# Token embedding, light and routed attention and a recurrent feed-forward part: the light phase written out, its routing work placed by tiles

## The edit

The layer norm of the light attention no longer takes statistics of its own: from the mean m and variance v of the embedded row it works out both factors, since the first norm leaves mean 0 and variance v/(v+eps); the second norm then scales the first one by sqrt(v+eps)/sqrt(v(1+eps)+eps^2). The first tile of tokens is prepared alone and the other three of its batch after it; VectorE adds the bias for the first two batches. The input loads come in another order, with a semaphore of their own for the token numbers and for what the first projections need. No loop is left in the light phase: each of the 64 tiles is written out, and the extra work is placed by tile: batches 2 to 15 in tiles 0 to 17, the largest score in tile 18, the descent in 19 to 38, the search in 39 to 53 (two bits in each), the selection in 54 to 57, the lists in 58, the positions in 59. In the descent a one-element exponential follows each logarithm. The masks are read where they lie and are no longer copied to `edge`.

```diff
+            def dve_add(dve, n, par, k):
+                dve.wait_ge(gathered[par][k], 16)
+                nc.vector.tensor_tensor(hres[:, n * EB + k, :], raw[:, par, k, :], tokb, ALU.add).then_inc(added, 1)
             def dve_stats(dve, n):
-                if tail(n):
-                    nc.vector.memset(carry[:, 2:3], 0.0).then_inc(var_ready, 1)
-                    return
                 dve.wait_ge(added, n * EB + EB)
-                nc.vector.memset(carry[:, 3:4], 0.0)
                 for k in range(EB):
-                    i = nc.vector.bn_stats(stats1[:, k, :], hres[:, bass.ds(n * EB + k, 1), :].rearrange("p a d -> p (a d)"))
+                    i = nc.vector.bn_stats(stats1[:, k, :], hres[:, n * EB + k, :])
                 i.then_inc(stats1_in, 1)
-                dve.wait_ge(stats1_in, n + 1)
-                nc.vector.memset(carry[:, 4:5], 0.0)
+                dve.wait_ge(stats1_in, n)
                 for k in range(EB):
                     i = nc.vector.bn_aggr(mv[:, k, :], stats1[:, k, :])
-                i.then_inc(var_ready, 1)
+                i.then_inc(agg_in, 1)
+                dve.wait_ge(agg_in, n)
+                nc.vector.tensor_scalar(va[:, 0, :], mv[:, :, 1], LN_EPS, None, ALU.add)
+                nc.vector.tensor_scalar(va[:, 1, :], mv[:, :, 1], 1.0 + LN_EPS, LN_EPS * LN_EPS, ALU.mult, ALU.add
+                                        ).then_inc(var_ready, 1)
...
+                nc.vector.tensor_tensor(again[:], rstd[:, 1, :], sd[:, 0, :], ALU.mult).then_inc(again_ready, 1)
+                if past(n - 1):
+                    dve.wait_ge(hn_saved, (n - 1) * 16)
...
-            def dve_stats2(dve, n, par):
-                dve.wait_ge(normed, n + 1)
-                nc.vector.memset(carry[:, 5:6], 0.0)
+            def act_norm2(act, n, par):
+                act.wait_ge(again_ready, n)
+                act.wait_ge(normed, n)
+                act.wait_ge(xn_saved, n * 16)
+                if n == 1:
+                    act.wait_ge(xT_done, 3)
                 for k in range(EB):
-                    i = nc.vector.bn_stats(stats2[:, k, :], hn[:, par, k, :])
-                i.then_inc(stats2_in, 1)
-                dve.wait_ge(nmr_ready, n + 1)
-                dve.wait_ge(stats2_in, n + 1)
-                nc.vector.memset(carry[:, 6:7], 0.0)
-                for k in range(EB):
-                    nc.vector.bn_aggr(mv[:, EB + k, :], stats2[:, k, :])
+                    i = nc.scalar.activation(xnb[:, k, :], hn[:, par, k, :], ACT.Identity, scale=again[:, k:k + 1])
+                i.then_inc(xn_done, 1)
...
+            def dve_first(dve, part, lo, hi):
+                for k in range(lo, hi):
+                    dve_add(dve, 0, 0, k)
+                    dve.wait_ge(added, k + 1)
+                    i = nc.vector.bn_stats(stats1[:, k, :], hres[:, k, :])
+                i.then_inc(first_stats, 1)
+                dve.wait_ge(first_stats, part)
+                for k in range(lo, hi):
+                    i = nc.vector.bn_aggr(mv[:, k, :], stats1[:, k, :])
+                i.then_inc(first_agg, 1)
+                dve.wait_ge(first_agg, part)
+                nc.vector.tensor_scalar(va[:, 0, lo:hi], mv[:, lo:hi, 1], LN_EPS, None, ALU.add)
+                nc.vector.tensor_scalar(va[:, 1, lo:hi], mv[:, lo:hi, 1], 1.0 + LN_EPS, LN_EPS * LN_EPS, ALU.mult, ALU.add
+                                        ).then_inc(first_var, 1)
+                dve.wait_ge(first_sd, part)
+                nc.vector.reciprocal(rstd[:, :, lo:hi], sd[:, :, lo:hi]).then_inc(first_rstd, 1)
+                dve.wait_ge(first_rstd, part)
+                nc.vector.tensor_tensor(again[:, lo:hi], rstd[:, 1, lo:hi], sd[:, 0, lo:hi], ALU.mult)
+                for k in range(lo, hi):
+                    i = nc.vector.tensor_scalar(hn[:, 0, k, :], hres[:, k, :],
+                                                mv[:, k, 0:1], rstd[:, 0, k:k + 1], ALU.subtract, ALU.mult)
+                i.then_inc(first_again, 1)
+            def act_first(act, part, lo, hi):
+                act.wait_ge(first_var, part)
+                nc.scalar.activation(sd[:, :, lo:hi], va[:, :, lo:hi], ACT.Sqrt).then_inc(first_sd, 1)
+                act.wait_ge(first_again, part)
+                for k in range(lo, hi):
+                    i = nc.scalar.activation(xnb[:, k, :], hn[:, 0, k, :], ACT.Identity, scale=again[:, k:k + 1])
+                i.then_inc(first_xn, 1)
...
+            FIRST = 2
+            def embed_at(g):
+                cycle, j = divmod(g, 5)
+                first = FIRST + 4 * cycle
+                n = first + j
+                e = Extra()
+                def dots_of(m, half):
+                    return lambda dve: dve_dots(dve, m, m % 2, half)
+                def both_dots(m):
+                    def both(dve):
+                        for half in range(2):
+                            dve_dots(dve, m, m % 2, half)
+                    return both
+                if g == 0:
+                    e.dve_2 = both_dots(1)
+                elif j == 0:
+                    e.dve_2 = dots_of(first - 1, 1)
+                elif j == 1:
+                    e.dve_2 = dots_of(first, 1)
+                elif j == 2:
+                    e.dve_2, e.dve_5 = dots_of(first + 1, 0), dots_of(first + 1, 1)
+                elif j == 3:
+                    e.dve_2, e.dve_5 = dots_of(first + 2, 0), dots_of(first + 2, 1)
+                if j in (0, 1, 2) or j == 4:
+                    m = first + 3 if j == 4 else n
+                    if m < NB:
+                        e.dve_1 = lambda dve: dve_stats(dve, m)
+                        e.act_early = lambda act: act_root(act, m)
+                        if j != 2:
+                            e.dve_3 = lambda dve: dve_norm(dve, m, m % 2)
+                            e.act_end = lambda act: act_norm2(act, m, m % 2)
+                            e.saves = m
+                        if j in (0, 4):
+                            e.dve_5 = dots_of(m, 0)
+                else:
+                    e.dve_1 = lambda dve: dve_norm(dve, first + 2, first % 2)
+                    e.act_end = lambda act: act_norm2(act, first + 2, first % 2)
+                    e.saves = first + 2
+                if g == 0:
+                    e.act_early = lambda act: (act_norm2(act, 1, 1), act_root(act, 2))
                 return e
...
                 def logs(act):
                     act.wait_ge(sum_out, i + 1)
                     nc.scalar.activation(lse[:], lsum[:], ACT.Ln).then_inc(ln_done, 1)
+                    nc.scalar.activation(table_in[:], ident[:, 0:1], ACT.Exp)
...
-            FIRST = 2
-            EMBED_END = NB // 4
-            G_DESCENT = NB // 4
-            G_SEARCH = G_DESCENT + ITERS // 4
-            PER_GROUP = (2, 2, 1, 1)
-            G_SELECT = G_SEARCH + SEARCH_BITS // sum(PER_GROUP)
-            between = {EMBED_END - 1: {0: lambda: embed(NB - 2, 0), 1: lambda: embed(NB - 1, 1),
-                                       2: lambda: embed(NB, 2), 3: first_max},
-                       NT // 4 - 1: {1: positions},
-                       G_SELECT: {0: select_1, 1: select_2, 2: select_3, 3: select_4}}
-            def extra_of(it, k):
-                if it == 0:
-                    return embed(FIRST + k, k)
-                return between[it][k]() if k in between.get(it, {}) else None
-            def in_embed(it, k):
-                return embed(it * 4 + (FIRST + k), k)
-            def in_descent(it, k):
-                return descend(it * 4 + (k - 4 * G_DESCENT))
-            def in_search(it, k):
-                return search(it * sum(PER_GROUP) + (sum(PER_GROUP[:k]) - sum(PER_GROUP) * G_SEARCH), PER_GROUP[k] == 2,
-                              it * 4 + (k - 4 * G_SEARCH))
-            def groups(eng, tile, before_search=None, before_select=None, group=None):
-                def alone(it):
-                    if group:
-                        group(it)
-                    for k in range(4):
-                        tile(it, k, extra_of(it, k), it < NT // 4 - 1 or k < 2, it < NT // 4 - 1 or k < 1)
-                def loop(first, end, kind):
-                    with eng.Fori(first, end) as it:
-                        if group:
-                            group(it)
-                        for k in range(4):
-                            tile(it, k, kind(it, k), True, True)
-                alone(0)
-                loop(1, EMBED_END - 1, in_embed)
-                alone(EMBED_END - 1)
-                loop(G_DESCENT, G_SEARCH, in_descent)
-                if before_search:
-                    before_search()
-                loop(G_SEARCH, G_SELECT, in_search)
-                if before_select:
-                    before_select()
-                for it in range(G_SELECT, NT // 4):
-                    alone(it)
+            T_MAX = 18
+            T_DESCENT = T_MAX + 1
+            T_SEARCH = T_DESCENT + ITERS
```

(240 more changed lines are left out.)

32 lines of the change are left out of this document (10 added, 22 removed).

## What the kernel has to compute

```
e      = table.T[x] + bias                          # 4 x 2048 tokens, 256 wide
h      = layernorm(e)                               # input of the attention block, eps 1e-5
# light attention, 8 heads of 64, windows of 64 tokens that see one window to each side
xn     = layernorm(h) * ln_gamma + ln_beta          # a second norm over the first
q,k,v  = split(xn @ qkv_w)
light  = softmax(mask(q k^T / 8)) v  @ out_w
# routing, once for queries and once for keys/values: 256 of 2048 tokens of each batch
s      = h . tok
20 times: a = cur*(logk - logsumexp((s+b)/cur)); b = -relu(s+a); cur = max(0.7*cur, 0.03)
scores = exp((s+a+b)/cur);  idx = top_k(scores, 256)
# heavy attention on the routed tokens (rms norm, rotary positions, one null key/value), scattered back
e      = e + light + heavy
out    = e + recurrent feed-forward of layernorm(e)
```

## The kernel as it stood

| | us |
|---|---|
| time, median of 3 runs | 1622.33 (1619.71 to 1632.1) |
| profiled execution, its own time | 1618.9 |
| its span | 1617.1 |
| TensorE matmul busy | 1431.7 (89%) |
| VectorE busy | 949.0 (59%) |
| ScalarE busy | 722.3 (45%) |
| GpSimd busy | 248.6 (15%) |
| first TensorE transpose starts | 30.0 |
| first score matmul of tile 0 starts | 50.3 |
| last addition of the light phase starts | 1004.9 |

### One profiled run, no edit

How to read it: one execution, slowest core, us unless ns; L and a number is a source line. 1 busy time by engine, 2 the same in 40 slices (tenths; PEclk the granted TensorE clock), 3 DMA queues, 4 the chain that set the end, 5 groups by cost and what they waited for, 6 DMA issues and landing times. The chain is left out here.

```text
span 1617.1 us, 39654 instructions
## 1 busy us (share of the span) xinstructions
PE 1431.7 (89%) x15238; PEld 1073.7 (66%) x15238; DVE 949.0 (59%) x3707; ACT 722.3 (45%) x1938; POOL 248.6 (15%) x282
## 2 busy tenths in 40 slices
PE   2788888998899899999999897788879979999996
PEld 1667677877777787888888785365654544645544
DVE  4688798655555555555555745687664544535522
ACT  1666677776676675555555443122212221322312
POOL 6775000000000000000000002500014041140202
PEclk9988999999999999999999999799969989999999
DMA  6343121100000000000000021200113021040101
GB/s 171 97 132 108 62 86 64 54 12 10 12 11 9 12 12 9 14 11 10 10 10 10 9 58 31 99 4 20 21 28 61 0 77 28 30 75 0 52 0 52
DMA packets 55182, 63.37 MB, mean 39 GB/s; under 512 B 13952, under 2 KB 49152, under 8 KB 54912
## 3 DMA queue, kind: packets, MB, share of 16 engines
q1 hardware_dynamic: 47616, 41.94, 8.2%
q0 software_dynamic: 7424, 19.41, 5.3%
HBM read 35.10 MB, written 26.23 MB: 38 GB/s over the span
## 5 line engine op out<-in xcount | busy, mean ns | idle before, releaser
L258 PE MATMUL ps_a<-xT,wqkv 128*128 128x128 f32 x2048 | 281.6, 291 | 55.2 <-DVE mx L470 42.2
L258 PEld LDWEIGHTS ps_a<-xT,wqkv 128*128 128x128 f32 x2048 | 256.8, 202 | 68.2 <-DVE mx L470 26.2
L431 ACT ACTIVATE prob<-prob,nmx 128x192 f32<-128x192 f32 x512 | 226.4, 444 | 122.8 <-DVE nmx L474 122.2
L1651 PE MATMUL fps_g<-fxT,fw 128*128 128x512 f32 x384 | 172.9, 608 | 14.5 <-DVE fz L1793 9.7
L1718 ACT ACTIVATE fgates<-fps_g,fbias 128x512 f32<-128x512 f32 x96 | 62.2, 686 | 245.3 <-PE fps_g L1662 125.5
L1651 PEld LDWEIGHTS fps_g<-fxT,fw 128*128 128x128 f32 x384 | 74.1, 195 | 108.0 <-issue 103.1
L329 PE MATMUL ps_cd<-wo,oT 128*128 128x256 f32 x512 | 129.2, 396 | 6.3 <-issue 5.5
L1662 PE MATMUL fps_g<-fcT,fw 128*128 128x512 f32 x288 | 125.6, 593 | 0.0
L269 PE MATMUL ps_b<-wqkv,xT 128*64 128x256 f32 x1024 | 125.0, 386 | 0.0
L329 PEld LDWEIGHTS ps_cd<-wo,oT 128*128 128x128 f32 x512 | 93.1, 192 | 40.6 <-issue 29.4
L409 ACT ACTIVATE xT<-ps_cd,gb 128x128 f32<-128x128 f32 x128 | 51.4, 452 | 152.7 <-PE ps_cd L230 148.4
(11 more groups left out here) (230 smaller groups left out, 2516.8 us busy)
## 6 DMA issues: line engine op xcount, KB each, us to landing
norm_rows<-h_wqo SPq DMA_DIRECT2D x16, 512.0 KB, 3.0
light_rows<-h_rows SPq DMA_DIRECT2D x16, 512.0 KB, 3.8
out<-fy SPq DMA_DIRECT2D x32, 256.0 KB, 2.1
stage<-light_rows SPq DMA_DIRECT2D x61, 128.0 KB, 2.0
fw<-in_ffn_w SPq DMA_DIRECT2D x1, 2048.0 KB, 9.0
wqkv<-in_wqkv SPq DMA_DIRECT2D x1, 1536.0 KB, 7.5
h_wkv<-in_table,idc POOLq DMA_INDIRECT x64, 3.0
h_wkv<-in_heavy_kv_w SPq DMA_DIRECT2D x1, 1024.0 KB, 5.5
```

The lines of the kernel that those rows point to most:

```text
L258: i = nc.tensor.matmul(ps[:, m * P:(m + 1) * P], wqkv[:, c, col + m * P:col + (m + 1) * P], xT[:, c, :], start=(c == 0), stop=(c == DC - 1))
L431: i = nc.scalar.activation(prob[:, u, :, h, :], prob[:, u, :, h, :], ACT.Exp, bias=nmx[:, u, h:h + 1], scale=SCALE, accum_out=den[:, at:at ...
L1651: i = nc.tensor.matmul(ps_g[:, m * 3 + q, :], w[:, q, c, m * P:(m + 1) * P], xT[:, b, c, :], start=(c == 0), stop=(b == 0 and c == DC - 1))
```

## Forecast, written ahead of the run

The prediction took TensorE, at about 13.5 us a tile when never kept waiting, to bound the light phase; 13 (start) + 29 (embedding stage) + 18 (descent) = 60 us off 1622 gave 1562 us, range 1540 to 1592.

## On the chip

The kernel now needs 5.3% less time.

The kernel after the change takes 1540.24 us (median of 4 runs, 1532.4 to 1541.97), the one before 1622.34. The ratio over all the runs is 0.9474, with a 95% interval of 0.9423 to 0.9525: faster by 5.3% (the two medians alone give 0.9494, which is 82 us).

The account below looks back on a forecast made before the run.

Parts of the forecast that it names:

- the place of the loops: Light phase written out: only a risk, fetches keeping TensorE waiting 1.5 us in each of 64 tiles, 96 us back, 1658 us.
- The lower bound: Whole kernel: 1540 us if embedding stage and descent both come near 13.5 us a tile (13 + 46 + 26 = 85 us).
- the early load: Descent: loading the exponential's table before the scores arrive gives about 0.9 us in each of twenty tiles, 18 us.
- The start: Start of the light phase: TensorE's first transpose at about 17 us instead of 30.00, 13 us gained.
- The embedding stage: Embedding stage: VectorE no longer sets the pace, a tile falls from 16.4 to 14.6 us, 29 us over sixteen tiles.
- fourteen batches go over eighteen tiles: Embedding stage: this spread, with the second statistics dropped, stops VectorE setting the pace; both together 29 us.
- two tests a tile in the search: Search: TensorE time is kept; five tiles of work are freed that TensorE hides anyway, so nothing gained.

## Review

### Why the prediction was wrong

**The outcome and its main cause.** The kernel became 5.3% faster because TensorE, which bounds the light phase, lost most of its idle time there. Up to the start of the phase's last addition TensorE idled for 113.3 us before and 50.1 after, and its time at half clock fell from 54.6 to 17.1 us. The phase ends 81.5 us earlier: 16.6 at the start, 37.2 in the embedding stage and 30.3 in the descent, less 2.6 in the tiles behind. The largest part that one edit of the kernel before gave alone is the writing out of the loops: 26 us (1620.14 to 1594.09).

**The step that failed** was the place of the loops. The forecast added up 60 us (13 at the start, 29 in the embedding stage, 18 in the descent) and so 1562 us. The measured gain is 82 us by the medians and 85 by the ratio, which puts the time at 1537 us on the scale of before. The forecast named the written-out loops only as a risk, a fetch of every instruction that might keep TensorE waiting, and gave them nothing in its sum. They were a gain. In the kernel before, each return of the descent loop fetched TensorE's instructions again, nine blocks of 16,384 bytes a pass, and TensorE stood idle for 3.1 to 3.5 us in the tile at its head; right behind that the granted clock fell to half, 1.2 GHz, for 3.4 us. A head cost some 4 us. Straight code is fetched too, 117 blocks against 104, and the descent showed no stall like that.

**The lower bound** of the forecast, 1540 us, was meant for both stages near 13.5 us a tile. They came to 13.99 and 13.5, so the pace was close to it, though the reason given for the descent was not the whole one. The bound is also not what its own terms give: 85 us off 1622 are 1537, and a fall from 15.1 to 13.5 us over twenty tiles is 32 us and not 26.

**Why the averages misled.** The forecast divided the descent's idle time, 24 us, by its tiles, found 1.3 us a tile, and took it for the 1.28 us of a table load. The two numbers agree by chance. In fact three tiles in four idled for 0.8 us and the fourth for 3.1 to 3.5. With the loops written out alone the descent (tile 16 to 36) went from 304.1 to 286.6 us; with the early load added to that, to 273.2; after the change twenty such tiles take 271.6. So 18 us were forecast for the early load, it gives 13 there, and the other 17 are the loops'. The Trainium skill (ScalarE: Activation LUTs, What ACT_TABLE_LOAD costs) gives about 1283 ns for such a load, and all twenty records of it in the logarithm's line have 1283 ns. What a load costs the kernel depends on what it delays.

**In the descent it is the fetch, not the loop.** In the built program the body of the descent, 1,687 instructions, touched 8 blocks, and the body of the search, 1,697, touched 7. With 150 instructions that do nothing put ahead of them, the descent touched 7 and the search 8. Now the descent had no long tile and no instruction fetch over one pass, and the search had 25 fetches in 160 us and first tiles of 19.2 to 20.5 us instead of 13.4. The Trainium skill (Runtime: NRT & Kernel Launch, Instruction fetch mechanics) gives TensorE's instruction store 128 KiB, refilled in blocks of 16 KiB; an estimate from these figures is room for 8 blocks. It also says that prefetch is purely sequential and that a taken branch to a target outside "the current 2-page window" has to wait for a fetch. By that rule both loops would wait at each return. The trace agrees for the body that touches 8 blocks and not for the one of 7, which ran three passes in 160 us without one fetch, and there the measurement decides. Why 8 blocks do not stay and 7 do was not tested. That a block behind the loop is fetched as well would explain it, and the nine fetches in a pass over a body of 8 fit that.

**The start** was forecast at 17 us for the first transpose and came at 13.54: right in kind and 3.5 us too small. VectorE adds the first tile at 10.54 us, where GpSimd had begun at 16.41. This is read from the two traces; no run took this part of the change alone.

**The embedding stage** was forecast at 14.6 us a tile and measured 13.99 over its first fifteen tiles, from 16.34. The loops are 5.7 us of that: with them written out alone the fifteen tiles went from 245.1 to 239.4 us. Not all of it is TensorE's fetch, as the head of the embedding loop stayed long (20.0 us for 21.0) when only TensorE's program was moved, with VectorE waiting there for 2.99 us without a releaser (2.92 in the kernel before). That VectorE's load holds TensorE back there is shown: the second statistics put back into the kernel after cost 10 us (1550.44 against 1540.24), and TensorE's idle time in 240 us went from 15.3 to 25.7. That fourteen batches go over eighteen tiles, the other half of that argument, is worth nothing that can be measured: with one batch a tile the kernel took 1542.32 us, as VectorE's 12.7 us in such a tile stay below TensorE's 13.4. Part of the stage's gain is the clock: it was 0.93 of full speed over 240 us and is 0.98. That is 34 us and 10 us at half clock, an estimate of some 12 us lost less, and at most that, as TensorE idled in part of it; the forecast had no term for it.

**What stays open.** From the kernel before with written-out loops and the early exponential (1587.61) to the kernel after (1540.24) it is 47 us. The start has 16.6 of them and the second statistics about 10. The other 20 lie in the embedding stage for the most part: its first fifteen tiles took 237.6 us in the former kernel, and 220.0 in the kernel after with the second statistics put back. TensorE's time at half clock in them was 30.7 us in the one and 0 in the other, by estimate up to 15 of these 17.6 us. Which edit did that is not known: the order of the two norms, ScalarE's shorter second norm and the dropped mask copies were not run apart. Nor is it settled why the early exponential, worth 13 us in the descent with the loops written out, brings 6 to the end. In the profiles 3.9 us were lost before the first addition, where it had not run yet, and 2.9 in the last seven tiles, which had 6.8 us more at half clock.

**Right:** that TensorE bounds the light phase and runs at about 13.5 us a tile once nothing keeps it waiting (13.4 in the search, 13.5 in the descent); that two tests a tile in the search cost next to nothing; that the parts behind the light phase stay (612.2 and 614.9 us).

### What to carry to other kernels

Before an idle time is divided by a number of tiles, look at the tiles one by one: a period of four in their lengths points at the loop, an even excess at the work. In this kernel a loop over some 1,700 TensorE instructions cost next to nothing or 4 to 7 us a pass, depending on where its body lay in the blocks of the program; the instruction queue of the DMA view told which, and so whether to write it out. Price a gap on the bounding engine with the clock that follows it.

### What the runs showed of the hardware

- A loop of 1,697 TensorE instructions ran from 700 to 860 us without an instruction fetch; one of 1,687 fetched nine blocks in each pass of 61 us. Their position in the program decides: moved by 150 places they changed roles, and the kernel was 0.6% slower by instructions that do no work (1632.33 for 1620.14 us).
- Where TensorE idled for 1.4 and 2.5 us at a head in the search, the granted clock of that stage was 0.95 instead of 1.00; in the descent there had been 3.4 us at half clock behind each such head.
- Time gained in one place was lost in part in another: with the early exponential the last seven tiles, not changed, took 93.9 us instead of 91.0, with 10.2 us at half clock instead of 3.4.
